# Moving the residual loads from ScalarE's queue to SyncE's, and the bias add to a later place, in a grouped expert and LoRA feed-forward kernel

## The chip, the cores and the metric

The kernel runs on one core of one Trainium2 chip. The metric is the device time of one execution in microseconds. TensorE (PE) multiplies, VectorE (DVE) and ScalarE (ACT) work on elements, GpSimd (POOL) and SyncE (SP) mostly issue DMA transfers; ACT issues transfers as well. Each engine works through its own instructions in order, and semaphores order the engines among each other.

## The reference

Only what is computed is kept here; x is (128, 64, 1024) in float32, and each of the 128 samples names one of 16 experts.

```python
w = L0_cond_weight[itok]                        # (128, 1024, 1024)
y = einsum('bsi,boi->bso', x, w)                # one expert per sample
h = einsum('bsd,nrd->nbsr', y, lora_A)          # 8 LoRAs of rank 16
lora_out = einsum('nbsr,nor->bso', h, lora_B * (2 * lora_weights)[:, None, None])
out = x + (einsum('bsd,od->bso', y, W) + bias + lora_out)
```

## The kernel before

The kernel first folds W and the eight LoRAs into one matrix, weff, in DRAM. Float32 products are made of three TensorE passes: each operand is split into a rounded high part and the remainder, the low part, and high x high, high x low and low x high are summed.

**Tile stage.** The samples are sorted by expert into 72 slots of two samples (`SLOTS`), each a tile of 128 rows. For each slot POOL loads x (`load_x`), DVE transposes it and makes the low part, ACT rounds the high part, TensorE multiplies it with the expert's matrix, and ACT moves the result from PSUM and stores it to `y_scr` in DRAM (`move_y`). SP loads the next expert's matrix from DRAM (`load_next_expert`); weff comes last, as one more matrix.

**Pieces.** Beside the tile stage the kernel prepares a Winograd-Strassen form of the product with weff: 7 half-size products in place of 8. In 16 pieces (`PIECES`) DVE forms the four combinations T2, T1, T3, T4 of weff's quarters, ACT rounds them, and POOL stores the high and low parts to DRAM (`store_piece`). Before the pair stage these combinations are loaded into the expert buffers: T2 with `load_first_comb` on ACT, which then loads the bias, and T1, T3 and T4 with one large DMA each for the high part (ACT) and the low part (SP).

**Pair stage.** The 64 tiles of y are handled in 32 pairs (`PAIRS`) of 256 rows; pair p uses buffer set q = p % 2. For a pair SP loads the tiles with `load_y` twice, 16 DMAs (`load_pair`). DVE transposes them into four blocks and forms four sums (`turn_pair`); ACT rounds seven operands (`round_op`); DVE makes seven low parts (`split_op`); TensorE makes seven products A11, A12, S2, S4, S1, S3, A22 of 12 matmuls each. The output rows of the pair start as the residual x, which `load_rest` loads into `out_rows[q]` with four DMAs; `add_bias` adds the bias in place; `take` and `add_rows` add the products to them; `store_out` on ACT stores them. DVE's order is that of its `out_step(p, q)`: transposes and sums of pair p+1, then the residual's wait and `add_bias` of pair p, `take` of A12, the seven low parts of p+1, then the other takes of pair p. Each engine's order is written out by hand; nothing is planned at run time, except that the slots, ranks and samples are read from tables in SBUF (`entry`, a table load into a register).

`load_pair` for pair p may begin when the transposes of pair p-2 are done (`y_turned`), and `load_rest` for pair p when the output of pair p-2 has been stored (`out_stored`). Before the change SP's loop holds nothing but `load_pair`, and ACT issues `load_rest(p + 1)` after the roundings for p+1. For the first pairs TensorE makes A11, A12, S2 and S4 of pair 0, the same four of pair 1, and then S1, S3 and A22 of pair 0 and of pair 1.

Of the kernel before, what the change touches and what calls it, by code (L numbers as in the profile page):

```python
# [23 lines left out]
def grouped_adaln_ffn_kernel(nc, x, ids, w, lora_a, lora_b, base_w, bias, lora_weights, out):  # L24
# [36 lines left out]
    with ctx:  # L61
# [9 lines left out]
        comb_hi = nc.dram_tensor("comb_hi", [P, PIECES, P], f32, kind="Internal").ap()  # L71
        combs_hi = nc.dram_tensor("combs_hi", [P, PIECES, 3 * P], f32, kind="Internal").ap()
        comb_lo = nc.dram_tensor("comb_lo", [P, PIECES, P], f32, kind="Internal").ap()
        combs_lo = nc.dram_tensor("combs_lo", [P, PIECES, 3 * P], f32, kind="Internal").ap()
# [221 lines left out]
        def _(sp):  # L296
# [16 lines left out]
            def load_y(t, group, u):  # L313
# [8 lines left out]
                if isinstance(group, int) and group == 0:  # L322
                    sp.wait_ge(x_turned, 2 * (t + SLOTS) - (2 * RING - 2))
                elif u == 0:
                    sp.wait_ge(y_turned, group * 8 - 4)
                for p in range(2):
                    sp.wait_ge(stored[p], stores[p])
                if u == 2 and not (isinstance(group, int) and group == 0):
                    sp.wait_ge(y_turned, group * 8)

                for h in range(2):
                    rows = y_scr[bass.ds(pos[h], 1)].rearrange("a (j m) n -> (a j) m n", m=2)
                    for q in range(QUADS):
                        sp.dma_start(x_raw[b][BLK * q:BLK * (q + 1), 2 * h:2 * h + 2, :],  # L334
                                     rows[:, :, q * SEG:(q + 1) * SEG]).then_inc(y_loaded[b], 16)

# [36 lines left out]
            for u in range(AHEAD):  # L373
                if u < 2:
                    load_y(u, 0, u)
                load_next_expert(SLOTS - AHEAD + u)
            for u in range(2, RING):
                load_y(u, 0, u)
            other = sp.snap((entry(sp, n_ranks, 0, EXPERTS) + 1) % 2)

            sp.wait_ge(piece_free, PIECES + 1)
            sp.wait_ge(tile_done, SLOTS)
            sp.dma_start(beside(w_lo, other).rearrange("p g f -> p (g f)").bitcast(f32),
                         combs_lo.rearrange("p g f -> p (g f)")).then_inc(other_combs, 16)
# [4 lines left out]

            for q in range(2):  # L390
                load_pair(1, q)
            with sp.Fori(2, PAIRS // 2) as g:
                for q in range(2):
                    load_pair(g, q)
# [5 lines left out]
        def _(pool):  # L400
# [69 lines left out]
            with pool.Fori(3, SLOTS // RING) as g:  # L470
# [7 lines left out]
                pool.wait_ge(piece_stored, g * 64 - 128)  # L478
                pool.nop().then_inc(piece_free, 1)
            store_piece(PIECES - 1)  # L480
            pool.wait_ge(piece_stored, 64 * PIECES)
            pool.nop().then_inc(piece_free, 1)

        @program.scalar
        def _(act):
# [153 lines left out]
            def load_first_comb():  # L639
# [9 lines left out]
            def load_rest(p, q, count=None):  # L649

                samples = [entry(act, order_sample, 4 * p + s, SAMPLES - 1) for s in range(4)]
                if count is not None:
                    act.wait_ge(out_stored[q], count)
                for s in range(4):
                    act.dma_start(out_rows[q][s * BLK:(s + 1) * BLK, :, :],
# [586 lines left out]
```

## Time and profile before

| | us |
|---|---|
| median of three runs | 1450.36 |
| lowest and highest | 1447.27, 1452.43 |
| profiled execution, device time | 1447.27 |
| its span, first to last instruction | 1445.5 |
| TensorE busy in it | 1394.7 |
| VectorE busy | 1181.6 |
| ScalarE busy | 476.3 |
| GpSimd busy | 381.6 |

The profiled execution is the lowest of the three; its device time holds 1.8 us outside the span. Busy times count the work of an engine. Time in which an engine's queue issues a DMA or reads a table is not in them, which is why SyncE has no row. The mean granted clock of TensorE was 0.987 of full.

### The profile page before, as it was taken

The numbers are of one execution on the slowest core, as the hardware profiler recorded it, in microseconds if no ns is written. First come the engines' busy times: TensorE is split into PE (matmuls) and PEld (weight loads), VectorE is DVE, ScalarE is ACT, GpSimd is POOL, SyncE is SP. The second block draws the span as 40 slices with busy tenths as digits, with TensorE's granted clock in tenths as the row PEclk, the third lists the DMA queues.
The fourth block names the chain that finished last, engine by engine and source line by source line (L and its number), as shares of the span: only waits on it lengthen the run. The fifth ranks groups of instructions, "written<-read, shape, count | busy, mean of one in ns | idle before, by whom it ended". The sixth has DMA issues, their size and how long they took to land.

```text
span 1445.5 us, 32884 instructions
## 1 busy us (share of the span) xinstructions
PE 1394.7 (96%) x5882; PEld 1109.7 (77%) x5883; DVE 1181.6 (82%) x1772; ACT 476.3 (33%) x681; POOL 381.6 (26%) x715
## 2 busy tenths in 40 slices
PE   7998989999999999999999499999999999999997
PEld 4887868888888788787788378888888888888886
DVE  7868666878886688568884489999999999999995
ACT  5334344445543344434443122211222222122220
POOL 4365554455544455565510000000000000000000
PEclk9999999999999999999999799999999999999999
DMA  8967567767876657768867866766677666667643
GB/s 256 336 182 234 153 212 209 214 188 237 238 226 201 204 175 228 233 174 258 251 209 261 216 147 167 169 165 161 164 171 169 161 153 162 156 160 168 162 111 82
DMA packets 170831, 279.02 MB, mean 193 GB/s; under 512 B 33696, under 2 KB 137632, under 8 KB 162336
## 3 DMA queue, kind: packets, MB, share of 16 engines
q10 hardware_dynamic: 26672, 112.74, 28.2%
q1 hardware_dynamic: 118576, 107.55, 28.0%
q0 software_dynamic: 25536, 58.24, 13.5%
q14 instruction: 35, 0.29, 0.1%
q8 instruction: 12, 0.20, 0.1%
HBM read 194.51 MB, written 83.89 MB: 193 GB/s over the span
## 4 chain that ended last, share of the span: by engine, by line
PE 55%; issue 15%; DVE 13%; SPq 4%; DMA 3%; ACT 3%; DVEq 2%; POOL 1%; POOLq 1%; ACTq 1%
PE ps L1208 14%; PE ps L1203 14%; PE ps L1205 14%; DVE w_lo L796 5%; PE ps L1090 4%; PE ps L1097 4%; PE ps L1094 4%; DVE rows_by L731 3%; DVE x_turn L827 2%; ACT w_hi L498 2%; DMA w_place<-in_L_cond_weight_dram 2%; SPq L334 1%; DMA x_raws<-y_scr 1%; DVEq L273 1%; POOL x_raws L285 1%
## 5 line engine op out<-in xcount | busy, mean ns | idle before, releaser
L285 POOL DMA_DIRECT2D x_raws<-in_x_dram x560 | 299.7, 535 | 321.1 <-issue 162.1
L1090 PE MATMUL ps<-w_hi,x_both 128*128 (+1 forms) x976 | 252.3, 400 | 13.0 <-ACT x_both L506 7.0
L1203 PE MATMUL ps<-w_hi,op_hi 128*128 x896 | 248.0, 399 | 15.4 <-ACT op_hi L633 14.9
L1208 PE MATMUL ps<-w_hi,op_lo 128*128 x896 | 247.5, 398 | 4.2 <-DVE op_lo L960 4.2
L1094 PE MATMUL ps<-w_hi,x_both 128*128 (+1 forms) x976 | 247.9, 395 | 0.0
L1205 PE MATMUL ps<-w_lo,op_hi 128*128 x896 | 247.4, 398 | 0.0
L1097 PE MATMUL ps<-w_lo,x_both 128*128 (+1 forms) x976 | 247.4, 395 | 0.0
L1090 PEld LDWEIGHTS ps<-w_hi,x_both 128*128 128x128 f32 x976 | 185.1, 190 | 61.4 <-issue 14.6
L1094 PEld LDWEIGHTS ps<-w_hi,x_both 128*128 128x128 f32 x976 | 183.6, 188 | 45.2
L1097 PEld LDWEIGHTS ps<-w_lo,x_both 128*128 128x128 f32 x976 | 182.9, 187 | 44.9
L1203 PEld LDWEIGHTS ps<-w_hi,op_hi 128*128 128x128 f32 x896 | 169.4, 189 | 57.8 <-issue 16.4
L498 ACT ACTIVATE w_hi<-rows_by 128x1024 f32 (+1 forms) x136 | 144.4, 1062 | 198.4 <-DVE rows_by L731 197.6
L1208 PEld LDWEIGHTS ps<-w_hi,op_lo 128*128 128x128 f32 x896 | 168.8, 189 | 47.2 <-DVE op_lo L960 5.4
L1205 PEld LDWEIGHTS ps<-w_lo,op_hi 128*128 128x128 f32 x896 | 169.1, 189 | 41.8
L731 DVE STREAM_TRANSPOSE rows_by<-w_place 128x1024 f32<-128x1024 f32 x132 | 162.3, 1238 | 28.8 <-issue 15.1
L679 ACT ACTIVATE common<-ps 128x512 f32<-128x512 f32 x32 | 19.2, 599 | 486.4 <-issue 434.7
L796 DVE TENSOR_TENSOR w_lo<-rows_by,w_hi 128x1024 f32 (+1 forms) x136 | 162.6, 1196 | 9.0 <-ACT w_hi L498 8.8
L827 DVE STREAM_TRANSPOSE x_turn<-x_raws 128x256 f32<-128x256 f32 x288 | 102.3, 413 | 50.1 <-issue 31.2
L960 DVE TENSOR_TENSOR op_lo<-block,op_hi 128x512 fp32r<-128x512 f32 x224 | 137.5, 683 | 5.7 <-ACT op_hi L633 5.7
L970 DVE TENSOR_TENSOR rows_by<-ps,rows_by 128x512 f32<-128x512 f32 x160 | 107.0, 686 | 30.3 <-PE ps L1208 26.8
L633 ACT ACTIVATE op_hi<-block 128x512 fp32r<-128x512 f32 x224 | 121.3, 621 | 20.5 <-DVE block L943 14.2
L506 ACT ACTIVATE x_both<-x_turn 128x512 fp32r<-128x512 f32 x144 | 88.7, 631 | 101.3 <-DVE x_turn L827 99.4
(125 smaller groups left out, 867.1 us busy)
## 6 DMA issues: line engine op xcount, KB each, us to landing
w_place<-in_L_cond_weight_dram SPq DMA_DIRECT2D x480, 128.0 KB, 4.2
y_scr<-rows_by ACTq DMA_DIRECT2D x72, 512.0 KB, 4.9
x_raws<-in_x_dram POOLq DMA_DIRECT2D x560, 64.0 KB, 3.4
x_raws<-y_scr SPq DMA_DIRECT2D x512, 64.0 KB, 3.2
rows_by<-in_x_dram ACTq DMA_DIRECT2D x128, 256.0 KB, 5.1
out_dram<-rows_by ACTq DMA_DIRECT2D x128, 256.0 KB, 3.8
weff<-fold_sb POOLq DMA_DIRECT2D x8, 512.0 KB, 11.0
piece_raw<-weff POOLq DMA_DIRECT2D x64, 64.0 KB, 4.0
```

Source lines behind the costliest of these rows:

```text
L285: eng.dma_start(x_raw[b][BLK * q:BLK * (q + 1), 2 * h:2 * h + 2, :], rows[:, :, q * SEG:(q + 1) * SEG]).then_inc(loaded, 16)
L498: nc.scalar.activation(dst, w_turn[c % TURN][:, :, :], COPY).then_inc(w_rounded, 1)
L731: nc.vector.transpose(w_turn[c % TURN][:, :, :].rearrange("p t (m j) -> p m t j", j=BLK), raw.rearrange("p m (t i) -> p m t i", i=BLK)).th ...
L796: tt(lo, w_turn[c % TURN][:, :, :], hi, ALU.subtract).then_inc(w_ready, 1)
L827: last = nc.vector.transpose(x_turn[h][:, :, s * TOK:(s + 1) * TOK].rearrange("p t (j m) -> p m t j", m=2), x_raw[raw][:, 2 * s:2 * s + 2, ...
L960: tt(op_lo[q][i][:, :, :], block[q][i][:, :, :], op_hi[q][i][:, :, :], ALU.subtract).then_inc(op_ready, 1)
L1090: mm(ps[b][:, cols], x_hi[b][:, t, :], hi[t], start=t == 0, stop=False)
L1094: mm(ps[b][:, cols], x_lo[b][:, t, :], hi[t], start=False, stop=False)
L1097: last = mm(ps[b][:, cols], x_hi[b][:, t, :], lo[t], start=False, stop=t == KT - 1)
L1203: mm(bank[i], op_hi[q][i][:, t, :], hi[t], start=t == 0, stop=False)
L1205: mm(bank[i], op_hi[q][i][:, t, :], lo[t], start=False, stop=False)
L1208: last = mm(bank[i], op_lo[q][i][:, t, :], hi[t], start=False, stop=t == KH - 1)
```

## The change

- `load_rest` moves from ACT to SP. On SP the order is now: rest of pair 0 (after the last expert matrix is ready), tiles 2 and 3, a wait for all tile stores, rest of pair 1, tiles of pair 2, and then alternately the tiles of pair k+1 and the rest of pair k.
- DVE adds the bias to pair 0 before its first transposes. In `out_step(p)` it no longer adds the bias to pair p ahead of `take(A12)`, but to pair p+1 between the takes of S1 and S3.
- The combinations lie in DRAM as `[PIECES, P, HALF]` instead of four tensors with the partition outermost. A piece is stored with two DMAs instead of four, with 2 KB per partition.
- T2 is loaded with eight DMAs of 512-byte runs instead of two of 2 KB runs. T1, T3 and T4 are loaded with two DMAs of 1.5 KB runs, both from ACT after the last `move_y`, instead of two of 24 KB runs, one of them from SP.
- SP no longer waits for `piece_free` and `tile_done` ahead of the tile loads of pair 2.

```diff
-        comb_hi = nc.dram_tensor("comb_hi", [P, PIECES, P], f32, kind="Internal").ap()
-        combs_hi = nc.dram_tensor("combs_hi", [P, PIECES, 3 * P], f32, kind="Internal").ap()
+        comb_hi = nc.dram_tensor("comb_hi", [PIECES, P, HALF], f32, kind="Internal").ap()
...
# SP
-                elif u == 0:
-                    sp.wait_ge(y_turned, group * 8 - 4)
+                elif u % 2 == 0:
+                    sp.wait_ge(y_turned, group * 8 + (4 * (u // 2) - 4))
...
+            def load_rest(p, q, free=None, count=0):
+                samples = [entry(sp, order_sample, 4 * p + s, SAMPLES - 1) for s in range(4)]
+                if free is not None:
+                    sp.wait_ge(free, count)
+                for s in range(4):
+                    sp.dma_start(out_rows[q][s * BLK:(s + 1) * BLK, :, :],
+                                 x[bass.ds(samples[s], 1)].rearrange("a (j m) n -> (a j) m n", m=2)).then_inc(rest_loaded[q], 16)
...
+            ranks = entry(sp, n_ranks, 0, EXPERTS)
+            load_rest(0, 0, w_ready, sp.snap(ranks * CHUNKS + CHUNKS))
             for u in range(2, RING):
                 load_y(u, 0, u)
-            other = sp.snap((entry(sp, n_ranks, 0, EXPERTS) + 1) % 2)
-            sp.wait_ge(piece_free, PIECES + 1)
-            sp.wait_ge(tile_done, SLOTS)
-            sp.dma_start(beside(w_lo, other).rearrange("p g f -> p (g f)").bitcast(f32),
-                         combs_lo.rearrange("p g f -> p (g f)")).then_inc(other_combs, 16)
+            for b in range(2):
+                sp.wait_ge(stored[b], 16 * (SLOTS // 2))
+            load_rest(1, 1)
...
+            load_pair(1, 0)
+            with sp.Fori(0, PAIRS // 2 - 2) as g:
+                load_pair(g + 1, 1)
+                load_rest(g * 2 + 2, 0, out_stored[0], sp.snap(g * 64 + 64))
+                load_pair(g + 2, 0)
+                load_rest(g * 2 + 3, 1, out_stored[1], sp.snap(g * 64 + 64))
+            load_pair(PAIRS // 2 - 1, 1)
             for q in range(2):
-                load_pair(1, q)
-            with sp.Fori(2, PAIRS // 2) as g:
-                for q in range(2):
-                    load_pair(g, q)
+                load_rest(PAIRS - 2 + q, q, out_stored[q], 64 * PAIRS // 2 - 64)
# POOL, store_piece
-                for comb, combs, held in ((comb_hi, combs_hi, piece_hi), (comb_lo, combs_lo, piece_lo)):
-                    pool.dma_start(comb[:, bass.ds(i, 1), :].rearrange("p a f -> p (a f)"),
-                                   held[:, T2, :].bitcast(f32)).then_inc(piece_stored, 16)
-                    pool.dma_start(combs[:, bass.ds(i, 1), :].rearrange("p a f -> p (a f)"),
-                                   held[:, T1:, :].rearrange("p b m -> p (b m)").bitcast(f32)).then_inc(piece_stored, 16)
+                for comb, held in ((comb_hi, piece_hi), (comb_lo, piece_lo)):
+                    pool.dma_start(comb[bass.ds(i, 1)].rearrange("a p f -> (a p) f"),
+                                   held[:, :, :].rearrange("p b m -> p (b m)").bitcast(f32)).then_inc(piece_stored, 16)
# ACT, load_first_comb
                 for comb, held in ((comb_hi, w_hi), (comb_lo, w_lo)):
-                    act.dma_start(held[:, bass.ds(par, 1), CHUNKS // 2:CHUNKS, 0:KH, :].rearrange("p a c t m -> p (a c) (t m)").bitcast(f32),
-                                  comb[:, :, :].rearrange("p (c g) f -> p c (g f)", g=4)).then_inc(first_comb, 16)
+                    for c in range(CHUNKS // 2):
+                        act.dma_start(held[:, bass.ds(par, 1), CHUNKS // 2 + c, 0:KH, :].rearrange("p a t m -> p (a t) m").bitcast(f32),
+                                      comb[c * 4:(c + 1) * 4, :, T2 * P:(T2 + 1) * P].rearrange("g p f -> p g f")).then_inc(first_comb, 16)
# ACT, after the last move_y
-            act.dma_start(beside(w_hi, other).rearrange("p g f -> p (g f)").bitcast(f32),
-                          combs_hi.rearrange("p g f -> p (g f)")).then_inc(other_combs, 16)
+            for comb, held in ((comb_hi, w_hi), (comb_lo, w_lo)):
+                act.dma_start(beside(held, other).bitcast(f32), comb[:, :, P:HALF].rearrange("g p f -> p g f")).then_inc(other_combs, 16)
             for i in (S3, A22):
                 round_op(0, 0, i)
-            load_rest(0, 0)
-            for b in range(2):
-                act.wait_ge(stored[b], 16 * (SLOTS // 2))
-            load_rest(1, 1)
...
# ACT, out_step
-                if stores is not None:
-                    load_rest(p + 1, 1 - q, stores)
                 store_out(p, q)
# DVE, out_step
-                dve.wait_ge(rest_loaded[q], rests)
-                add_bias(q)
                 dve.wait_ge(rest_biased, p * 2 + 2)
                 take(p, q, A12, 0, 0)
...
                 take(p, q, S1, 0, 1, 2)
                 take(p, q, S1, 1, 1)
+                if not last:
+                    dve.wait_ge(rest_loaded[1 - q], rests)
+                    add_bias(1 - q)
                 take_common(p, q, S3, 1)
...
+            dve.wait_ge(bias_loaded, 16)
+            dve.wait_ge(rest_loaded[0], 64)
+            add_bias(0)
             wait_y(0, 16 * 2 * QUADS)
             turn_pair(0, 0)
```

## Rows read from the trace of the kernel before

**Rows 1.** The page: span, and TensorE's and the others' busy us (share, instructions)

```profile
span 1445.5 us, 32884 instructions
...
PE 1394.7 (96%) x5882; PEld 1109.7 (77%) x5883; DVE 1181.6 (82%) x1772; ACT 476.3 (33%) x681; POOL 381.6 (26%) x715
```

**Rows 2.** Busy time by stretch: length, PE, PEld, DVE, ACT, POOL, clock, DMA, GB/s

```profile
0.00:760.00 760.00, 736.06 (x3092) 583.32 (x3094) 577.82 (x869) 331.67 (x417) 381.59 (x715) 0.99 0.73 220
800.00:1000.00 200.00, 185.16 (x772) 147.26 (x773) 177.50 (x266) 42.50 (x79) 0.00 (x0) 0.95 0.70 169
1106.00:1345.00 239.00, 239.00 (x1021) 191.69 (x1020) 227.54 (x341) 52.50 (x99) 0.00 (x0) 1.00 0.67 161
```

**Rows 3.** Waits of SP's queue, 1106 to 1345: total us, times, longest

```profile
SPq L327 <- DVE block L943: 19.8, 7, 2.9
SPq L329 <- DVE block L943: 19.3, 6, 3.3
```

**Rows 4.** Timeline of VectorE, two stretches: start us, us, engine, line

```profile
1104.10 2.49 DVE L943 STREAM_TRANSPOSE block<-x_raws 128x512 f32<-128x512 f32 x4
...
1109.29 2.35 DVE L991 TENSOR_TENSOR rows_by<-rows_by,bias_sb 128x1024 f32<-128x1024 f32 x2
...
1120.57 0.68 DVE L979 TENSOR_TENSOR common<-ps,common 128x512 f32<-128x512 f32 x1
...
1123.83 2.48 DVE L943 STREAM_TRANSPOSE block<-x_raws 128x512 f32<-128x512 f32 x4
...
1399.54 2.48 DVE L943 STREAM_TRANSPOSE block<-x_raws 128x512 f32<-128x512 f32 x4
```

**Rows 5.** Tile loads of line 334, 1100 to 1142: issue ns min/median/max

```profile
L334 SPq DMA_DIRECT2D x_raws<-y_scr x35: 563/564/1507, 1099.9 to 1140.9; - x35
```

**Rows 6.** The chain of waits, 745 to 880: start us, us, what

```profile
781.16 0.27 SPq L273
...
781.75 0.27 SPq L273
...
788.72 19.23 DMA x_raws<-y_scr
```

**Rows 7.** Timeline of ScalarE's queue, 1100 to 1142

```profile
1104.27 2.75 ACTq L686 DMA_DIRECT2D out_dram<-rows_by  x4
...
1112.16 2.03 ACTq L655 DMA_DIRECT2D rows_by<-in_x_dram  x4
```

**Rows 8.** Rest loads of line 655, 1000 to 1400

```profile
DMA to landing us min/median/max: 2.9/4.6/6.3
```

**Rows 9.** DMA issues, 740 to 860: engine, operation, KB, us to landing

```profile
out_dram<-rows_by ACTq DMA_DIRECT2D x8, 256.0 KB, 3.8
...
bias_sb<-in_L_ffn_bias_dram ACTq DMA_DIRECT2D x1, 512.0 KB, 12.4
```

**Rows 10.** Timelines of VectorE, ScalarE and TensorE where the pairs begin

```profile
772.78 2.49 DVE L943 STREAM_TRANSPOSE block<-x_raws 128x512 f32<-128x512 f32 x4 [7.38 <-DMA x_raws<-y_scr]
...
808.53 2.49 DVE L943 STREAM_TRANSPOSE block<-x_raws 128x512 f32<-128x512 f32 x4 [20.39 <-DMA x_raws<-y_scr]
...
775.56 0.71 ACTq L644 DMA_DIRECT2D w_hi<-comb_hi  x1
...
777.00 0.63 ACTq L647 DMA_DIRECT2D bias_sb<-in_L_ffn_bias_dram  x1
...
783.93 1.10 PE L1203 MATMUL ps<-w_hi,op_hi 128*128 x4
...
810.22 2.07 PE L1203 MATMUL ps<-w_hi,op_hi 128*128 x4 [14.93 <-ACT op_hi L633]
...
818.18 2.08 PE L1208 MATMUL ps<-w_hi,op_lo 128*128 x4 [4.18 <-DVE op_lo L960]
...
829.16 1.11 PE L1203 MATMUL ps<-w_hi,op_hi 128*128 x4
```

**Rows 11.** Tile loads of line 334, 745 to 880: issue ns min/median/max

```profile
L334 SPq DMA_DIRECT2D x_raws<-y_scr x98: 563/564/9149, 754.9 to 879.9; - x98
```

More of the change, by code:

```diff
@@ L70, in grouped_adaln_ffn_kernel @@
         y_scr = nc.dram_tensor("y_scr", [POS, TOK, D], f32, kind="Internal").ap()
-        comb_hi = nc.dram_tensor("comb_hi", [P, PIECES, P], f32, kind="Internal").ap()
-        combs_hi = nc.dram_tensor("combs_hi", [P, PIECES, 3 * P], f32, kind="Internal").ap()
-        comb_lo = nc.dram_tensor("comb_lo", [P, PIECES, P], f32, kind="Internal").ap()
-        combs_lo = nc.dram_tensor("combs_lo", [P, PIECES, 3 * P], f32, kind="Internal").ap()
+        comb_hi = nc.dram_tensor("comb_hi", [PIECES, P, HALF], f32, kind="Internal").ap()
+        comb_lo = nc.dram_tensor("comb_lo", [PIECES, P, HALF], f32, kind="Internal").ap()
         EXPERT_BYTES = KT * D * 4
@@ L323, in load_y @@
                     sp.wait_ge(x_turned, 2 * (t + SLOTS) - (2 * RING - 2))
-                elif u == 0:
-                    sp.wait_ge(y_turned, group * 8 - 4)
+                elif u % 2 == 0:
+                    sp.wait_ge(y_turned, group * 8 + (4 * (u // 2) - 4))
                 for p in range(2):
                     sp.wait_ge(stored[p], stores[p])
-                if u == 2 and not (isinstance(group, int) and group == 0):
-                    sp.wait_ge(y_turned, group * 8)
                 for h in range(2):
@@ L477, in _ @@
                 load_x(RING * g + 3, 3)
-                pool.wait_ge(piece_stored, g * 64 - 128)
+                pool.wait_ge(piece_stored, g * 32 - 64)
                 pool.nop().then_inc(piece_free, 1)
             store_piece(PIECES - 1)
-            pool.wait_ge(piece_stored, 64 * PIECES)
+            pool.wait_ge(piece_stored, 32 * PIECES)
             pool.nop().then_inc(piece_free, 1)
@@ L643, in load_first_comb @@
                 for comb, held in ((comb_hi, w_hi), (comb_lo, w_lo)):
-                    act.dma_start(held[:, bass.ds(par, 1), CHUNKS // 2:CHUNKS, 0:KH, :].rearrange("p a c t m -> p (a c) (t m)").bitcast(f32),
-                                  comb[:, :, :].rearrange("p (c g) f -> p c (g f)", g=4)).then_inc(first_comb, 16)
+                    for c in range(CHUNKS // 2):
+                        act.dma_start(held[:, bass.ds(par, 1), CHUNKS // 2 + c, 0:KH, :].rearrange("p a t m -> p (a t) m").bitcast(f32),
+                                      comb[c * 4:(c + 1) * 4, :, T2 * P:(T2 + 1) * P].rearrange("g p f -> p g f")).then_inc(first_comb, 16)
                 act.wait_ge(x_ready, 2 * SLOTS)
                 act.dma_start(bias_sb[:, :], bias.rearrange("(a n) -> a n", a=1).to_broadcast([P, D])).then_inc(bias_loaded, 16)
[L649 to L655, printed above, removed]
-                                  x[bass.ds(samples[s], 1)].rearrange("a (j m) n -> (a j) m n", m=2)).then_inc(rest_loaded[q], 16)
             for u in range(RING):
@@ L687, in store_out, with out_step @@
                                   out_rows[q][s * BLK:(s + 1) * BLK, :, :]).then_inc(out_stored[q], 16)
-            def out_step(p, q, stores=None):
+            def out_step(p, q, last=False):
                 copy_common(p, q)
-                if not isinstance(p, int) or p < PAIRS - 1:
+                if not last:
                     for i in range(OPS):
                         round_op(p + 1, 1 - q, i)
-                if stores is not None:
-                    load_rest(p + 1, 1 - q, stores)
                 store_out(p, q)
@@ L699, in _ @@
             with act.Fori(0, PAIRS // 2 - 1) as g:
-                out_step(g * 2 + 1, 1, g * 64 + 64)
-                out_step(g * 2 + 2, 0, g * 64 + 64)
-            out_step(PAIRS - 1, 1)
+                out_step(g * 2 + 1, 1)
+                out_step(g * 2 + 2, 0)
+            out_step(PAIRS - 1, 1, True)
         @program.vector
@@ L1016, in out_step @@
                 take(p, q, S1, 1, 1)
+                if not last:
+                    dve.wait_ge(rest_loaded[1 - q], rests)
+                    add_bias(1 - q)
                 take_common(p, q, S3, 1)
@@ L1026, in _ @@
                 split_op(0, 0, i)
-            dve.wait_ge(bias_loaded, 16)
             out_step(0, 0, 16 * 2 * QUADS, 64)
             with dve.Fori(0, PAIRS // 2 - 1) as g:
-                out_step(g * 2 + 1, 1, g * 128 + 256, g * 64 + 64)
+                out_step(g * 2 + 1, 1, g * 128 + 256, g * 64 + 128)
                 out_step(g * 2 + 2, 0, g * 128 + 256, g * 64 + 128)
-            out_step(PAIRS - 1, 1, 0, 32 * PAIRS, True)
+            out_step(PAIRS - 1, 1, 0, 0, True)
             route_steps[:] = [spread_step, compared_step, opened_step, slots_step, listed_step]
@@ L1193, in pair_products @@
                         if i == S2:
-                            pe.wait_ge(first_comb, 32)
+                            pe.wait_ge(first_comb, 16 * CHUNKS)
                         elif i == S1:
```

## The prediction

> **What bounds the kernel now.** I read the page's busy times first, then the engines' busy time by stretch. In both the reader is to see that TensorE is busy for 1394.7 of 1445.5 us, that it loses 24 us in the first 760 us, nearly 15 us just after 800 and nothing in 1106 to 1345, where VectorE is busy for 227.5 of 239 us [rows 1, 2]. So in the pair loop TensorE is the bound, VectorE is 5% behind it, and the only stall worth removing lies in the change from tiles to pairs.
>
> Next I read SP's own waits, because the change gives SP work. In 1106 to 1345 SP waits 13 times for the transposes, 39.1 us in all, so 3.0 us a pair [rows 3]. The period of a pair is 1123.83 - 1104.10 = 19.7 us [rows 4]. SP is therefore not idle: it works 16.7 us of each 19.7. That is 16 loads at a typical 0.56 us (9.0 us), four table entries (2.4), and 5.3 us for register moves, the loop and a few issues that take up to 1.5 us [rows 5, 6]. This is the tightest engine after VectorE, and the page's table of busy times doesn't list it.
>
> **Part 1: load_rest goes from ACT to SP.** It has four table entries and four issues per pair. An entry costs 0.59 us from one to the next (781.16 to 781.75 [rows 6]), so 4 x 0.59 = 2.4 us. The four issues took 2.03 us on ACT [rows 7]; with the first one's registers some 2.2 us. Together 4.6 to 4.7 us a pair. On ACT this is hidden: ACT is busy for 52.5 of 239 us [rows 2]. On SP the cover is 3.0 us. SP's cycle becomes 16.7 + 4.7 = 21.4 us against 19.7 us: SP falls behind by 1.7 us a pair. Bounds of the cycle: if the long issues became short ones (1.51 against 0.56 us; I put under two a pair), it loses 1.5 us (19.9 us); if each of the four new issues costs 0.2 us more on SP, as a tile load's 0.56 us against 2.03 / 4 = 0.5 with its gap suggests, it gains 0.8 us (22.2 us). I take 21.4, since it is made of whole measured cycles.
>
> The Trainium skill (DMA: Bandwidth & Descriptors, SWDGE vs HWDGE vs iDMA) says that the time a sequencer needs to start a DMA is usually small beside the DMA itself, which would make the move free and the loop 19.7 us. Here the rows speak against it: the loads overlap, and SP's starting of them is the 16.7 us.
>
> How soon is the lag felt? The order on SP is now pair k+1's tiles, then the rest of pair k. The rest of k waits for the output of k-2, and VectorE now wants it inside step k-1, after the takes of S1. Call T the start of a step (the first transpose). The takes end at T; ACT's four stores take 2.75 us and land in 3.8, so the buffer is free at T + 6.6 [rows 7, 9]. SP issues for 2.2 us and the data land 4.6 us later: T + 13.4 [rows 8]. VectorE arrives there at T + 14.1 (1120.57 - 1104.10 = 16.5, less the 2.4 of the bias that moves behind it) [rows 4]. So the slack is under 1 us in place of the 10 us of before, and a lag of one pair is enough to use it up. What queues behind SP's late load: VectorE waits ahead of add_bias; behind it are take_common(S3), two add_rows and take(A22), 2.7 us; TensorE's S3 and A22 of the next pair wait for these banks, and the next pair's transposes and ACT's output stores follow. The loop from a store over SP back to a store is 6.6 + 2.2 + 4.6 + 2.4 + 2.7 = 18.5 us, below 21.4, so SP's issue sets the pace and not the round trip.
>
> **Part 2: add_bias after S1 instead of before A12.** The two adds (2.35 us) are the same work. They free the path from the transposes to op_lo. In the steady loop TensorE doesn't wait at all [rows 2], so this gives nothing; at the start it gives up to 2.4 us of the 4.2 us for which TensorE stood ahead of 818.18 [rows 10]. But for pair 0 VectorE now waits for the bias and the rest ahead of the first transposes.
>
> **Part 3: the start of the pairs.** Before: transposes of pair 0 at 772.78, TensorE's first product at 783.93, transposes of pair 1 at 808.53 (they waited for tiles), A11 of pair 1 at 810.22, its last third at 818.18, S1 of pair 0 at 829.16 [rows 10]. After: the bias is issued behind eight small loads instead of two, which start at 775.56 and go 0.8 us apart: at 782 instead of 777.00. It landed 12.4 us after its issue, with 2 MB ahead of it [rows 9, 10]. The same bytes are ahead, plus 1 MB of rest, so it lands at 789 to 792. Then 2.4 us of bias, 0.7 of transpose, 0.7 of rounding: TensorE's first product at 793 to 795 instead of 783.93, and op_lo at about 799. Four products of 2.81 us (239 us / 1021 matmuls x 12 [rows 2]) and the slower clock after the stall bring it to 809. ACT's copy and store of the last tile stand behind the roundings, so the stored tile is there only at 805, and the big combination loads start at 801.
>
> From here the two ends part. (a) ACT is free at once: VectorE turns pair 1 at 804 (its tiles no longer sit beside the 24 KB runs of the combinations: before, the last took 19.2 us [rows 6]), A11's low part is there at 811.4, and S1 of pair 0 waits for the combinations until 826 (6 MB from 801 at an estimated 240 GB/s, somewhat over the 220 of the first 760 us [rows 2]): 3 us gained. (b) ACT is held. One SP issue took 9.1 us [rows 11]: it stood behind the 3 MB transfer and 13 tile loads, by my count some 75 pieces on each of the 16 engines. The new combination loads have 16 x 128 runs of 1.5 KB each, 128 pieces per engine, twice. By that row ACT can't finish the second before some 180 of the 256 have moved, at about 819. Until then it rounds neither S3 nor A22 of pair 0; VectorE waits for them ahead of the transposes of pair 1 (821), op_lo comes at 828.4 (5.3 us of transposes and sums, 1.4 of a take and an add, 0.7 of its own), and S1 of pair 0 some 10 us later, four products less what is done already, at 838.5: 9 us lost. I take (b), as the row is of the same kind, and keep both.
>
> **Part 4: pieces stored with two DMAs instead of four.** POOL is busy for 381.6 of the first 760 us, half of them, and the 32 issues that go lie in its other half. TensorE's 24 us of loss there are the most that an earlier POOL could touch; I count nothing, with bounds of -2 and +1 us [rows 2].
>
> **The sum.** Case (b): T of step 1 is 9.3 us after S1 of pair 0 as before: 847.8. The store frees the buffer at 854.4, where the rest of pair 2 is issued; pair 4's tiles and four entries follow, so the rest of pair 3 is issued at 875.6 and SP sets the pace. The rest of pair 30 is 27 cycles later: 875.6 + 27 x 21.4 = 1453.4. Step 30 ends its bias and begins anew 11.9 us later (2.2 + 4.6 + 2.4 + 2.7): 1465.3. Before it began at 1399.54 [rows 4], and the span ended 46 us later, since TensorE had then two pairs to do. Now TensorE is nearly a pair ahead of the takes: S3 and A22 of pair 30 and pair 31 are left, 27.3 us to the last take, and 6.6 us for the store: 1499 us. Case (a) starts the pace at 866.8: 1490 us. Between them 1496 us of span, nearer to (b). The profiled execution took 1447.27 us for a span of 1445.5, and is the lowest of three; the median 1450.36 lies 3.1 us above. 1496 + 1.8 gives 1498 us, and I say 1499 us to allow for a part of that.
>
> **Rivals.**
> 1. *SP keeps up.* Its long issues vanish and the rests cost less than on ACT, so the cycle is at or under 19.7 us. For it: the margin between 19.9 and 19.7 is small at that bound. Against it: all of the 1.5 us would have to go. Time then: the start alone, -3 to +9 us: 1447 to 1460 us. The skill's rule in part 1 would put it here.
> 2. *The other side: faster.* As 1, and the start goes by case (a), or better, with the combinations landing by 823: TensorE's order is complete 3 to 6 us earlier, 1444 to 1447 us. It decides if SP's cycle stays under 19.7 us; from 19.9 on, 28 pairs eat 6 us.
> 3. *TensorE's clock.* In the SP-bound loop TensorE stands still 1.7 us a pair. After 14.9 and 4.2 us of standing still, four matmuls took 2.07 us instead of 1.1, the lower of its two levels, 1.2 GHz [rows 10]. If each pair lost 1.7 us in this way, the loss would fill the idle time; if it lost twice that, the cycle would be 23.1 us: 1545 us.
> 4. *The rest's round trip* (18.5 us) grows with the contention by over 3 us and sets the pace: at 22.5 us 1528 us.
>
> **How the numbers follow.** SP sets the pace: 0.75, with 1475 to 1515 us for it. Rivals 3 and 4 together 0.08. Rival 1: 0.09, half of it within 0.3%. Rival 2: 0.08, of it 0.05 faster by over 0.3% (4.4 us, about what a measurement of this kernel can tell from no change; it needs something from the tile stage too) and 0.03 within. Range for 8 in 10: 1464 to 1524 us, which takes in the bounds of the cycle (28 pairs times -1.5 or +0.8 us) as far as they are likely. Slower: 0.75 + 0.08 + 0.045, so 0.88; same 0.07, faster 0.05.
>
> **What would show it.** Right: SP no longer waits for the transposes in 900 to 1400; the step's period on VectorE is 21 to 22 us; VectorE waits ahead of add_bias for the rest's DMA; TensorE's busy time is about the same but spread, with gaps of about 1 us; the first product of pair 0 comes near 794. Case (b) shows as one ACT issue of the combinations lasting over 10 us. Wrong: a period of 19.7 us, or SP still waiting for transposes, which would mean that I overpriced the entries and issues on SP.

## The result, and the profile after

The changed kernel is slower: 1512.74 us median of 4 runs (1510.13 to 1513.65) against 1450.21 us (1447.27 to 1452.43, 4 runs), a ratio of 1.043 with a 95% interval of 1.0406 to 1.0453. The forecast was 1499 us, 1464 to 1524. Its profiled execution took 1515.89 us, with a span of 1514.1; it lies 3 us above the median, as that of the kernel before lay 3 us below its own, so the two profiles differ by more (68.6 us of span) than the medians do (62.5).

The page of the changed kernel, where [rows 1] are its counterpart: busy times, then the chain that ended last, by engine.

```profile
PE 1422.2 (94%) x5882; PEld 1100.6 (73%) x5883; DVE 1178.9 (78%) x1772; ACT 475.7 (31%) x681; POOL 364.5 (24%) x683
...
SPq 35%; issue 21%; PE 19%; DVE 12%; DMA 3%; ACT 3%; DVEq 2%; ACTq 2%; POOL 1%; POOLq 1%
SPq L330 22%; SPq L271 8%; PE ps L1085 6%; PE ps L1089 6%; PE ps L1092 6%; DVE w_lo L788 4%; SPq L340 3%; DVE rows_by L723 2%; DVE x_turn L819 2%; ACT w_hi L504 2%; DMA w_place<-in_L_cond_weight_dram 1%; DVEq L271 1%; POOL x_raws L283 1%; DMA bias_sb<-in_L_ffn_bias_dram 1%; SPq L283 1%
```

No engine has more instructions than before. TensorE's busy time is 27.5 us longer all the same, for the same 5882 matmuls; the window of TensorE further down shows where they are. And 35% of the chain is now the issuing on SP's queue (SPq): tile loads (L330), table entries (L271), rests (L340). The waits say the same. SP's own waits in 1106 to 1345, 39.1 us in [rows 3], are none at all. These are the waits of all engines in 900 to 1400 (us in total, times, longest):

```profile
ACT common L673 <- issue: 404.1, 23, 18.3
DVE rows_by L983 <- DMA rows_by<-in_x_dram: 67.9, 23, 3.9
PEld ps L1198 <- issue: 48.3, 84, 1.2
PEld ps L1203 <- DVE op_lo L952: 17.5, 23, 1.2
```

VectorE waits ahead of the bias add (L983) for the rest, 23 times and 3.0 us on average; the same list for the kernel before has no such wait. A step on VectorE, with SP's and ACT's queues beside it (the counterpart of [rows 4, 7]):

```profile
1217.87 2.48 DVE L935 STREAM_TRANSPOSE block<-x_raws 128x512 f32<-128x512 f32 x4
...
1234.50 2.36 DVE L983 TENSOR_TENSOR rows_by<-rows_by,bias_sb 128x1024 f32<-128x1024 f32 x2 [2.58 <-DMA rows_by<-in_x_dram]
...
1239.31 1.89 DVE L935 STREAM_TRANSPOSE block<-x_raws 128x512 f32<-128x512 f32 x3
```

```profile
1217.28 7.43 SPq L330 DMA_DIRECT2D x_raws<-y_scr  x8
1227.50 1.83 SPq L340 DMA_DIRECT2D rows_by<-in_x_dram  x4
```

```profile
1218.27 2.99 ACTq L680 DMA_DIRECT2D out_dram<-rows_by  x4
```

The buffer was free some 7 us after 1217.87, but SP was still at its tile loads and issued the rest at 1227.50. One cycle of SP, from the chain of waits (each start and duration; an entry is two L271 pieces):

```profile
1159.57 0.27 SPq L271
...
1162.28 0.34 SPq L340
1162.81 0.32 SPq L340
1163.31 0.32 SPq L340
1163.80 0.32 SPq L340
1164.30 0.29 SPq L271
...
1174.21 0.57 SPq L330
1174.96 0.64 SPq L330
1175.79 1.45 SPq L330
1177.42 1.19 SPq L330
1178.79 1.08 SPq L330
...
1181.53 0.27 SPq L271
```

The rest takes 1164.30 - 1159.57 = 4.7 us, as forecast in sum: four entries took 2.7 where the forecast had 2.4, and four issues 2.0 where it had 2.2. The tiles take 1181.53 - 1164.30 = 17.2 where the forecast had 16.7. The mean over 25 steps (first transposes of pair 5 to those of pair 30) is 21.80 us. TensorE in the windows of [rows 2]:

```profile
0.00:760.00 760.00, 738.58 (x3112) 585.70 (x3114) 582.72 (x876) 335.29 (x422) 364.52 (x683) 0.99 0.73 221
1106.00:1345.00 239.00, 227.75 (x925) 170.15 (x924) 204.37 (x309) 46.70 (x88) 0.00 (x0) 1.00 0.57 145
```

In 1106 to 1345 there are 925 matmuls in place of 1021, and a granted clock of 1.00, so 2.4 GHz throughout. Of the lost time only 239.00 - 227.75 = 11.3 us are gaps; the rest stands in the busy time, 0.246 us a matmul in place of 0.234, about 1.0 us for the 84 of a pair. The ends of matmuls are modelled in the profile, so these rows don't say whether they ran slower or stood still between two of them. The start of the pairs follows, first on ACT, then on TensorE, then on VectorE, for comparison with [rows 10]:

```profile
770.89 2.08 ACTq L651 DMA_DIRECT2D w_hi<-comb_hi  x4
773.06 7.40 ACTq L651 DMA_DIRECT2D w_lo<-comb_lo  x4
780.51 3.17 ACTq L654 DMA_DIRECT2D bias_sb<-in_L_ffn_bias_dram  x1
...
803.74 0.39 ACTq L667 DMA_DIRECT2D w_hi<-comb_hi  x1
804.23 3.24 ACTq L667 DMA_DIRECT2D w_lo<-comb_lo  x1
807.57 1.15 ACT L639 ACTIVATE op_hi<-block 128x512 fp32r<-128x512 f32 x2 [4.41 <-issue]
```

```profile
797.48 2.07 PE L1198 MATMUL ps<-w_hi,op_hi 128*128 x4 [18.08 <-ACT op_hi L639]
...
816.71 1.20 PE L1203 MATMUL ps<-w_hi,op_lo 128*128 x4 [3.44 <-DVE op_lo L952]
...
838.22 2.07 PE L1198 MATMUL ps<-w_hi,op_hi 128*128 x4 [10.35 <-issue]
```

```profile
793.53 2.36 DVE L983 TENSOR_TENSOR rows_by<-rows_by,bias_sb 128x1024 f32<-128x1024 f32 x2 [33.24 <-DMA bias_sb<-in_L_ffn_bias_dram]
```

Where the 68.6 us of span went, by VectorE's transposes: those of pair 2 begin at 849.3 instead of 838.5 (+10.8, the start); from there to those of pair 31 it takes 629.0 us instead of 561.1 (+67.9, the loop); and from there to the end 35.8 instead of 46.0 (-10.2, since TensorE has less left over).

### The profile page after: what moved, and what is told of

Its sections match the earlier page's. It is cut to its first block, busy times and chain, and to the rows that moved or that the text cites. A ratio compares the mean times of both kernels' runs of the same rounds, so it can differ in the third digit from the quotient of the medians.

```text
span 1514.1 us, 32881 instructions
## 1 busy us (share of the span) xinstructions
PE 1422.2 (94%) x5882; PEld 1100.6 (73%) x5883; DVE 1178.9 (78%) x1772; ACT 475.7 (31%) x681; POOL 364.5 (24%) x683
## 4 chain that ended last, share of the span: by engine, by line
SPq 35%; issue 21%; PE 19%; DVE 12%; DMA 3%; ACT 3%; DVEq 2%; ACTq 2%; POOL 1%; POOLq 1%
SPq L330 22%; SPq L271 8%; PE ps L1085 6%; PE ps L1089 6%; PE ps L1092 6%; DVE w_lo L788 4%; SPq L340 3%; DVE rows_by L723 2%; DVE x_turn L819 2%; ACT w_hi L504 2%; DMA w_place<-in_L_cond_weight_dram 1%; DVEq L271 1%; POOL x_raws L283 1%; DMA bias_sb<-in_L_ffn_bias_dram 1%; SPq L283 1%
## 5 line engine op out<-in xcount | busy, mean ns | idle before, releaser
L1198 PE MATMUL ps<-w_hi,op_hi 128*128 x896 | 258.8, 411 | 48.4 <-ACT op_hi L639 26.6
L1198 PEld LDWEIGHTS ps<-w_hi,op_hi 128*128 128x128 f32 x896 | 162.9, 189 | 118.1 <-issue 87.1
L983 DVE TENSOR_TENSOR rows_by<-rows_by,bias_sb 128x1024 f32<-128x1024 f32 x64 | 75.5, 1222 | 115.3 <-DMA rows_by<-in_x_dram 82.0
L962 DVE TENSOR_TENSOR rows_by<-ps,rows_by 128x512 f32<-128x512 f32 x160 | 106.7, 684 | 22.2 <-PE ps L1203 21.0
```

The source lines that it names most:

```text
L1198: mm(bank[i], op_hi[q][i][:, t, :], hi[t], start=t == 0, stop=False)
```

## The experiments

"Period" is the mean of the 25 steps named above; "S1" is the start of S1 of pair 0 on TensorE; "ratio" is against the kernel before on the same chip. The kernel before had medians of 1445.05 to 1450.21 us on the chips used, so times of different kernels are compared by what they are over it: 62.5 us for the changed kernel.

| kernel | median us | ratio (95%) | period | S1 |
|---|---|---|---|---|
| before | 1445 to 1450 | 1 | 19.38 (19.7 from pair 16 on) | 829.2 |
| after | 1512.74 | 1.043 (1.0406 to 1.0453) | 21.80 | 838.2 |
| rests on ACT, early bias | 1478.8 | 1.0224 (1.0196 to 1.0252) | 20.44 | 834.8 |
| rests on SP, old bias place | 1501.67 | 1.0389 (1.0359 to 1.042) | 21.93 | 820.3 |
| only pair 0's bias later | 1501.05 | 1.0376 (1.0348 to 1.0404) | 21.72 | 825.5 |
| one entry a rest | 1462.39 | 1.0107 (1.008 to 1.0135) | 19.95 | 838.2 |
| seven entries a rest | 1555.77 | 1.0753 (1.0724 to 1.0781) | 23.40 | 831.5 |
| layout only | 1445.67 | 0.9987 (0.9971 to 1.0002) | 19.38 | 827.1 |
| layout, combinations first | 1448.75 | 1.0014 (1.0001 to 1.0026) | 19.38 | 834.6 |
| rests on ACT, old bias place | 1443.09 | 0.9972 (0.9956 to 0.9989) | 19.38 | 820.8 |
| rests on POOL, early bias | 1467.37 | 1.0146 (1.0125 to 1.0167) | 20.11 | 834.9 |
| that start, reordered | 1443.13 | 0.9977 (0.9963 to 0.999) | 19.43 | 813.5 |
| reordered again | 1435.91 | 0.9923 (0.9911 to 0.9936) | 19.38 | 816.1 |

### 1. The rests of the loop back on ACT

```diff
# SP's loop: without the load_rest lines
-                load_rest(g * 2 + 2, 0, out_stored[0], sp.snap(g * 64 + 64))
# ACT, out_step, behind the roundings
+                if stores is not None:
+                    act_load_rest(p + 1, 1 - q, stores)
                 store_out(p, q)
```

> The changed kernel, but the rests of pairs 2 to 31 are issued by ACT after the seven roundings, as before the change; the rests of pairs 0 and 1 stay on SP, and so does the new place of the bias. If SP's issue sets the pace (21.8 us a pair in the changed kernel, of it 4.7 us for the rest), the period falls to TensorE's 19.7 us, SP waits for the transposes again for some 2.5 us a pair, and the time is S1 of pair 0 (838 us) + 609 + 7 + 2 = about 1456 us. If the early bias and the rest's way from the output store to the add set the pace, the period stays at 21 to 22 us and the time at 1500 to 1513 us. If the new memory layout of the combinations or the order on VectorE costs the time, nothing changes: 1513 us.

The period is 20.44 us and the time 1478.8 us, both between the two expectations, so neither was met. SP has slack again (900 to 1400):

```profile
SPq L325 <- DVE block L940: 83.6, 24, 4.0
```

So 1.4 of the 2.1 us a pair over the 19.7 that TensorE needs went with the move off SP's queue. The other 0.7 us are not SP's: it has slack, and VectorE waits for a rest that ACT issues behind its roundings (experiment 5).

### 2. The bias adds at their old place, the rests on SP

```diff
+                dve.wait_ge(rest_loaded[q], rests)
+                add_bias(q)
                 dve.wait_ge(rest_biased, p * 2 + 2)
                 take(p, q, A12, 0, 0)
...
-                if not last:
-                    dve.wait_ge(rest_loaded[1 - q], rests)
-                    add_bias(1 - q)
```

> The changed kernel with the bias add at its old place (ahead of the take of A12 of the same pair, and for pair 0 after its low parts); the rests stay on SP. SP's issue as the pace: the period stays at 21.8 us; the start is 10 to 15 us earlier and the rest has 10 us more slack, so 1485 to 1495 us. The early bias as the pace: the period falls to 19.7 us and the time to 1435 to 1450 us.

A miss by 7 us of the SP theory's numbers, and far from the other's: SP never waits and the period is 21.93 us, although the old place of the add leaves the rest over 9 us more. SP's price depended on timing: in 900 to 1400 only 6 of its 357 tile loads took over 0.7 us (70 of 368 in the changed kernel), but 28 of its 92 rest issues took over 0.5 us (none there), and table loads behind them were long too. One cycle (SP's queue, then a piece of the chain):

```profile
1155.57 13.41 SPq L330 DMA_DIRECT2D x_raws<-y_scr  x16
1171.76 2.54 SPq L340 DMA_DIRECT2D rows_by<-in_x_dram  x4
```

```profile
1174.92 1.51 SPq L271
```

ACT began its four stores at 1171.56 in this kernel. What SP issued in the few microseconds behind ACT's 256 KB transfers is what was long, here and in the other kernels; that the transfers are the cause was not tried apart.

### 3. Only the bias of pair 0 later

```diff
-            dve.wait_ge(bias_loaded, 16)
-            dve.wait_ge(rest_loaded[0], 64)
-            add_bias(0)
             wait_y(0, 16 * 2 * QUADS)
             turn_pair(0, 0)
             for i in range(OPS):
                 split_op(0, 0, i)
+            dve.wait_ge(bias_loaded, 16)
+            dve.wait_ge(rest_loaded[0], 64)
+            add_bias(0)
```

> The changed kernel, but the bias is added to pair 0 after its transposes and low parts instead of ahead of them. If the 18 us for which TensorE stands still before its first product of a pair come from this wait for the bias, the first product comes at 780 to 784 us instead of 797, S1 of pair 0 waits for the combinations until 815 to 820 instead of 838, and the time falls by 15 to 23 us to 1490 to 1498 us, with the period still 21.8 us. If SP's chain is what decides from the start and doesn't move with the first product, the gain is under 5 us.

The median is 55.4 us over the kernel before on its chip, where the changed kernel had 62.5: a gain of 7 us, 12 by the bare medians. All three figures of the expectation were missed in part: the first product came at 787.3 and not 780 to 784, S1 at 825.5 and not 815 to 820, the time at 1501 and not 1490 to 1498 us. The cause holds: in the profiles S1 comes 12.7 us earlier, 3.7 us before that of the kernel before, and the period barely moves. The early bias of pair 0 was the whole loss of the start and more.

### 4. One table entry a rest, and seven

The first has the residual of three samples in four taken from another sample; the second reads three entries that nothing uses.

```diff
-                samples = [entry(sp, order_sample, 4 * p + s, SAMPLES - 1) for s in range(4)]
+                samples = [entry(sp, order_sample, 4 * p, SAMPLES - 1)] * 4
# and the other kernel
+                samples = [entry(sp, order_sample, 4 * p + max(s, 0), SAMPLES - 1) for s in range(-3, 4)][3:]
```

> The changed kernel, but SP reads one table entry per rest instead of four and uses it for all four loads, so that all four quarters of a rest hold the same sample of x: the residual of three samples in four is another one's. The bytes and the number of loads are the same. SP's issue as the pace: three entries of 0.64 us less, the period falls by 1.9 us to 19.9 us, and the time by about 28 x 1.9 = 53 us, less what TensorE then takes over in the tail (up to 10 us): 1462 to 1475 us. The round trip of the rest as the pace: the same period of 21.8 us, 1510 to 1513 us.

> The changed kernel with seven table entries read on SP for each rest instead of four, three of them unused; the output is the same. If SP's issue sets the pace, each pair takes 3 x 0.62 = 1.9 us more: period 23.7 us, and 28 pairs add 53 us: 1560 to 1572 us. If the rest's round trip (store, SP, load, bias, takes) sets it, the entries are read ahead of the wait for the stores, so nothing or under 10 us is added.

Three entries fewer give 21.80 - 19.95 = 1.85 us a pair, three more cost 23.40 - 21.80 = 1.60. The first met its expectation; the second, 1555.8 us, is 4 us under its range, since an entry added cost 0.53 us and not 0.62. The entries stand ahead of SP's wait for the stores, so they can move the period only if SP's issuing sets it. This shows the prediction's main step.

### 5. The rests on POOL, early bias

```diff
# SP's loop: without the load_rest lines
+            with pool.Fori(0, PAIRS // 2 - 1) as g:
+                pool_load_rest(g * 2 + 2, 0, pool.snap(g * 64 + 64))
+                pool_load_rest(g * 2 + 3, 1, pool.snap(g * 64 + 64))
```

> The changed kernel with the rests of the loop (pairs 2 to 31) on the GpSimd queue, which has nothing else to do there; the early place of the bias adds stays. SP loses its 4.7 us a pair, and nothing stands ahead of a rest on its queue. If the early bias is slow only because its rest was issued late (behind ACT's roundings: 20.4 us a pair; on SP: 21.8), the period is 19.7 us and the time about 1447 to 1455 us, the start alone being left. If the early place of the bias costs by itself (store, load, bias, takes in one loop), the period is 20.2 to 20.6 as with the rests on ACT, and the time 1465 to 1480 us. A period over 21 would show that SP's issue was not the cause.

The period is 20.11 us, just under the second reading's range, and the time is within it. POOL, ACT and VectorE around one rest:

```profile
1209.78 2.74 ACTq L688 DMA_DIRECT2D out_dram<-rows_by  x4
```

```profile
1216.58 2.22 POOL L492 DMA_DIRECT2D rows_by<-in_x_dram  x4 [17.60 <-DMA out_dram<-rows_by]
```

```profile
1209.54 2.48 DVE L943 STREAM_TRANSPOSE block<-x_raws 128x512 f32<-128x512 f32 x4
...
1224.90 2.36 DVE L991 TENSOR_TENSOR rows_by<-rows_by,bias_sb 128x1024 f32<-128x1024 f32 x2 [1.31 <-DMA rows_by<-in_x_dram]
...
1229.71 2.48 DVE L943 STREAM_TRANSPOSE block<-x_raws 128x512 f32<-128x512 f32 x4
```

POOL issues the moment the store has landed, and still the loop is 1229.71 - 1209.54 = 20.2 us. The same three legs in each kernel (us):

| | step to rest's issue | to the bias add | to the next step | sum |
|---|---|---|---|---|
| forecast (to the buffer's release) | 6.6 | 6.8 | 5.1 | 18.5 |
| rests on POOL | 7.0 | 8.3 | 4.8 | 20.2 |
| rests on ACT (1215.79, 1223.93, 1231.52, 1236.33) | 8.1 | 7.6 | 4.8 | 20.5 |
| after, on SP | 9.6 | 7.0 | 4.8 | 21.4 |
| one entry a rest, on SP | 8.2 | 7.0 | 4.8 | 20.0 |

The last row is from the first kernel of experiment 4 (VectorE, then SP):

```profile
1207.65 2.48 DVE L935 STREAM_TRANSPOSE block<-x_raws 128x512 f32<-128x512 f32 x4
...
1222.87 2.36 DVE L983 TENSOR_TENSOR rows_by<-rows_by,bias_sb 128x1024 f32<-128x1024 f32 x2 [1.16 <-DMA rows_by<-in_x_dram]
1227.68 2.48 DVE L935 STREAM_TRANSPOSE block<-x_raws 128x512 f32<-128x512 f32 x4
```

```profile
1215.88 1.74 SPq L340 DMA_DIRECT2D rows_by<-in_x_dram  x4
```

In the two rows on SP the first leg is long because SP is late; in the other two it is not SP. So with the rests on POOL or ACT the early place of the bias holds the loop at 20.1 to 20.5 us, above the 19.7 us that TensorE needs. This is not a limit of the place alone, as each queue has legs of its own: POOL needs 8.3 us from the issue to the add, ACT issues only behind its roundings. On SP with one entry a rest the period is 19.95 us, below both, and SP still never waits. With POOL's 7.0 us for the first leg and SP's for the others, the round trip on SP comes to an estimated 18.8 us.

### 6. Both moves of the loop undone, and the layout alone

The first is the kernel of experiment 1 with the edit of experiment 2. The second is the kernel before with the new layout of the combinations and nothing else.

> The changed kernel with both moves of the loop undone (the rests on ACT again after the roundings, the bias adds at their old place), but the start as changed: its first two rests on SP, the bias of pair 0 late, both combinations on ACT. It completes the square with the changed kernel (period 21.8), the rests on ACT with the early bias (20.4) and the rests on SP with the old bias place (21.9). If SP's issue and the early bias are the two limits, the period is 19.7 us as before, with SP waiting for the transposes again, and the time 1436 to 1452 us. If the new layout or the start leave something behind in the loop, the period stays above 20.

> The kernel before with only the combination tables' new layout, the two stores of a piece instead of four, and the loads that match them (eight small loads for T2; the high combinations loaded by ACT and the low ones by SP, as before). The rests and the bias adds stay where they were. If SP's issue and the place of the bias are the whole of the loss, the loop's period is that of before, 19.7 us, and the new layout costs or gives only at the start: the tile stage ends about 4 us earlier (its last product at 776 to 780 us, as in the four kernels so far), pair 1's tiles land sooner for the small pieces beside them, and the big combinations land some 34 us after their issue instead of 19, so S1 of pair 0 begins at 815 to 830. Time 1435 to 1450 us. If the layout itself is what costs (a rival: many runs of 1.5 KB instead of 24 KB), S1 of pair 0 begins at 838 as in the changed kernel and the time is about 1455 us.

The first completes the square, by period: ACT and old place 19.38, ACT and early 20.44, SP and old place 21.93, SP and early 21.80. With rests on ACT and the old place SP waits again (1106 to 1345, as in [rows 3]):

```profile
SPq L325 <- DVE block L940: 32.9, 12, 3.2
```

The two costs don't add up: the larger limit sets the period. The layout alone changes nothing that can be told (0.9987), as its expectation had it.

### 7. The start in another order

> As the layout alone, but the big combinations are given the queues to themselves: SP waits for them before pair 3's tiles, and ACT loads the rest of pair 1 only after them. If their landing is what sets S1 of pair 0, it begins at 810 to 820 us, some 5 to 10 us before the kernel with the layout alone, and the time is 1427 to 1440 us. If the arrival of pair 1's tiles and its transposes set it, nothing changes (within 2 us).

A miss: S1 at 834.6, neither at 810 to 820 nor within 2 us of the 827.1 of the layout alone. The combinations did land early (issued at 786.2 and 787.0, landed 21.9 and 27.0 us later), but they were not what TensorE waited for. That was the rest of pair 0, which ACT issues behind them: VectorE waited 20.94 us for it here. The lines are those of the layout-only kernel (TensorE, then VectorE):

```profile
816.02 2.08 PE L1203 MATMUL ps<-w_hi,op_lo 128*128 x4 [13.40 <-DVE op_lo L955]
```

```profile
811.56 2.36 DVE L986 TENSOR_TENSOR rows_by<-rows_by,bias_sb 128x1024 f32<-128x1024 f32 x2 [15.24 <-DMA rows_by<-in_x_dram]
```

The kernel with both moves of the loop undone keeps the changed kernel's early rest of pair 0 on SP: this wait is not in it, S1 comes at 820.8 and the time is below before. From there I reordered the start:

```diff
# ACT: in the first version the bias is issued ahead of these, in the second behind the T2 loads
+                    for i in (A11, A12):
+                        round_op(0, 0, i)
                     load_first_comb()
-                    for i in (A11, A12, S2, S4, S1):
+                    for i in (S2, S4, S1):
                         round_op(0, 0, i)
# SP, behind pair 1's tiles (ACT keeps the high combinations)
+            sp.dma_start(beside(w_lo, beside_last).bitcast(f32), comb_lo[:, :, P:HALF].rearrange("g p f -> p g f")).then_inc(other_combs, 16)
# first version
+            sp.wait_ge(other_combs, 32)
             load_pair(1, 0)
...
+            load_rest(1, 1)
# second version
             load_pair(1, 0)
+            sp.wait_ge(other_combs, 32)
...
+            load_rest(1, 1)
```

The first version also adds pair 0's bias ahead of pair 1's transposes.

> The kernel with the loop undone (rests on ACT, old place of the bias adds), with the start put in another order: ACT issues the bias and rounds A11 and A12 of pair 0 ahead of the eight T2 loads, SP issues the low combinations so that ACT isn't held by them, SP waits for both combinations ahead of pair 2's tiles and the rest of pair 1, and the bias of pair 0 is added ahead of pair 1's transposes. In the kernel before it in this line TensorE stood still for 4.7, 5.8 and 3.9 us at the start: the first because ACT was held by its own issues, the second because ACT's late rounding held up pair 1's transposes, the third for the combinations. If these three causes are right, each gap shrinks, 14.4 us together become 5 to 10, S1 of pair 0 begins at 811 to 817 instead of 821, and the time is 1434 to 1440 us, against about 1446 of before. If the start is bound by the bytes that must move, not by who is held, the time stays at 1443 us.

> The kernel with the loop undone and the start as changed, with three things of its start moved: ACT rounds A11 and A12 of pair 0 ahead of the eight T2 loads (the bias behind them, and its add in its old place), SP issues the low combinations behind pair 1's tiles, and SP waits for both combinations only behind pair 2's tiles and ahead of the rest of pair 1. The first reordering brought S1 of pair 0 to 813.5 us instead of 821, and lost 9.3 us again because the rest of pair 1 was issued at 831 behind pair 2's tiles. If that is the whole of it, S1 of pair 0 begins at 811 to 815 here, no gap follows at 834, step 1 of the pairs begins about 8 us earlier than at 831.7, and the time is 1431 to 1438 us against 1446 of before. If pair 2's tiles beside the combinations hold these back as before, S1 comes at 818 or later and the time stays at 1440 to 1443 us.

The first brought S1 to 813.5, as expected, but its time is a miss (1443.1, not 1434 to 1440): pair 2's tiles and then the rest of pair 1 came late, and TensorE stood still for 9.3 us up to 843.36. The first of its three causes was wrong as well: with A11 and A12 rounded early the gap only moved to S2, which waited for the T2 loads (ACT was held for 12.15 us by the last four of them). TensorE there:

```profile
793.86 2.07 PE L1209 MATMUL ps<-w_hi,op_hi 128*128 x4 [8.61 <-DMA w_lo<-comb_lo]
...
843.36 2.08 PE L1214 MATMUL ps<-w_hi,op_lo 128*128 x4 [9.34 <-DVE op_lo L963]
```

The second lets pair 2's tiles go beside the combinations and holds back only the rest of pair 1. The combinations landed 23.7 and 24.0 us after 786.1 and 788.4, little later than in the first (22.0 and 22.3), and there is no late gap. S1 is at 816.1, 1 us past the expected range, and the time within it: 1435.91 us, ratio 0.9923 (0.9911 to 0.9936). It beats both kernels, by 0.8% in the case of the kernel before. Its moves were not tried one by one.

## Why the prediction was right, and where its steps missed

**SP's issue sets the pace: shown.** Entries on SP move the period (experiment 4), taking the rests away from SP gives SP its waits back (1). The added 4.7 us measured 4.7.

**The size of SP's cycle: 21.4 forecast, 21.8 measured.** The old part of the cycle, 16.7, grew to 17.1. In the cycle shown four long issues take 2.1 us more than 0.56 each; over 900 to 1400 the mean of this excess is 1.85 us a pair, and in the kernel before 1.53. The longest grew from 1.54 to 2.19 us. Over 28 cycles this is 11 of the 15 us by which the span missed case (b)'s 1499. The upper bound (22.2) held it. Long issues do grow in number here, 3.0 a pair over 0.7 us against 2.1, and the forecast had put "under two a pair".

**The slack and the round trip: about right.** The forecast gave the store-to-store loop 18.5 us and so no price. SP's own legs give an estimated 18.8 (5): the leg from the issue to the bias add was 7.0 us where 2.2 + 4.6 was taken. Rival 1, "SP keeps up", failed by SP's price and not by the place of the bias; with three entries fewer the loop came to 19.95 us. Rival 4 asked for the loop to reach 22.5, and it didn't.

**The bias move (part 2): right.** The two adds still take 2.36 us. What their move took from the kernel was cover, as part 1 said: the rest had over 9 us of slack at the old place and none at the new one. Behind SP's lag this cost nothing more: with the rests on SP the period is 21.93 at the old place and 21.80 at the new one.

**The start: the end was right by luck, the reason wrong.** S1 of pair 0 was put at 838.5 in case (b) and came at 838.2; the kernel with seven entries a rest, whose start differs in nothing else, had it at 831.5. But ACT wasn't held for 10 us by the combinations: the second issue took 3.24 us, the roundings were done by 808.7 and pair 1's transposes began at 809.5, close to case (a). TensorE then stood still for 10.35 us for the combinations. They landed 19.0 and 33.7 us after their issue, at 838, where (a) had 826. The first product was forecast at 793 to 795 and came at 797.5, because the bias landed at 793.5 (issued at 780.5, 13.0 us on its way) where the forecast had 789 to 792. The early wait for the bias, a sentence in the prediction, was the start's whole loss: moved away, S1 came at 825.5 (3).

**Where ACT was held.** The prediction looked for it at the big loads. It was at the eight T2 loads: 7.40 us for four of them in the changed kernel, 12.15 in another.

**The Trainium skill's rule** (DMA: Bandwidth & Descriptors, SWDGE vs HWDGE vs iDMA) is that starting a DMA usually costs little beside the DMA. For one tile load that is not far off: 0.56 us to issue, 2.5 us from issue to landing. What was drawn from it, a move that is free, failed, since the transfers overlap and their issues on one queue don't: 20 issues and 8 entries a pair fill all of 21.8 us on SP, and SPq is 35% of the chain.

**Piece stores (part 4).** Taken as nothing, and the layout alone gave nothing that can be told. In all twelve profiles with the new stores the last tile product ended at 776 to 783 us and in the one of before at 784; whether that is a gain of the stores was not tried apart, as the single profile of before can't tell it.

**TensorE's clock (rival 3).** In the loop no gap reached 0.9 us and the clock stayed at 1.00. With larger gaps it did give: in the kernel of experiment 2 they reach 2.3 us, and the granted clock of 900 to 1400 is 0.98. It fell to 1.2 GHz five times for 3.4 us, each time just behind a gap of 1.7 to 2.0 us, but not behind the one of 2.3:

```profile
900.00:1400.00 500.00, 469.51 (x1923) 363.08 (x1922) 424.56 (x637) 96.69 (x183) 0.00 (x0) 0.98 0.46 143
```

## What to carry to other kernels

Add up what a DMA queue's engine does in a period, table reads included, before giving it more: its share is in no table of busy times, only its waits for others show what is left. When a consumer is moved earlier, follow the loop from the buffer's release over the refill to the next release, with legs measured on the queue that carries the refill, and compare it with the period even if another limit looks larger. At a change of stages, list what each queue carries in order and ask for each waiting engine which transfer it really waits for; the large one isn't always it.

## What was not expected of the hardware

- **Two rates with busy DMA engines.** While the T2 loads of 512-byte runs moved beside others, the rate was 221 GB/s; while only the combinations' 1.5 KB runs moved on both queues, 373 GB/s. From the first reordered kernel, by stretch (the last two columns are DMA share and GB/s):

```profile
772.00:788.00 16.00, 13.26 (x57) 10.36 (x56) 3.75 (x7) 2.41 (x5) 0.00 (x0) 1.00 1.08 221
796.00:808.00 12.00, 12.00 (x45) 9.57 (x45) 11.83 (x20) 4.09 (x7) 0.00 (x0) 0.84 1.06 373
```

  The Trainium skill (DMA: Bandwidth & Descriptors, Specifications) gives 512 bytes as the least transfer for full rate. These rows don't decide on it. In the slower stretch a packet of 512 bytes took 43 ns on average and one of 8 KB 608 ns, so 12 and 13.5 bytes per ns: the long ones were hardly faster. In the other, 1.5 KB took 70 ns, 22 bytes per ns. A stretch with 512-byte runs alone wasn't measured.
- **Issues of one queue are long behind large transfers of another.** Of 368 tile loads of the changed kernel between 900 and 1400, 70 took over 0.7 us, and every one of them began within 6 us of ACT's first store. In the kernel before it was 52 of 398: 27 began 3 to 6 us behind ACT's first store, and 25 some 5 us behind ACT's first rest.
- **A table load can be held too:** 1.51 us in place of 0.27 behind a long rest on SP (experiment 2).
